# The score tile of a chunked scan keeps its 128 time columns in another order

## The edit

A column of A used to stand for time step t = 16 w + l at place t. It now stands at place 8 l + w (WIDE = 8): steps that are 16 apart are neighbours. A masked copy of level h then writes runs of 8 h elements instead of h. To match, the score matmuls of levels below 16 read R with w innermost, a step of 16 elements; levels 2 and 4 do so in two matmuls of 64 columns where there was one of 128. ScalarE's copies write A in steps of 8 elements. PRODUCT reads R in the new order, and the copy to oT reads PSUM in it and restores the order of time. The masks are built in the new order, once.

```diff
     RECT = 16
+    WIDE = T // RECT
...
                     for c in range(KC):
                         for r in range(4):
                             at = slice(32 * r, 32 * r + 32)
-                            later = R[at, :, c, :].rearrange("p e (n two h) -> p e n two h", two=2, h=h)[:, :, :, 1, :]
-                            mm = nc.tensor.matmul(pS[:, r, c * P:c * P + P].rearrange("p (e n h) -> p e n h", e=2, h=h),
-                                                  kT[par][at, c, g * T:g * T + T], later, start=True, stop=True)
+                            if h in (1, RECT // 2):
+                                later = R[at, :, c, :].rearrange("p e (w n two h) -> p e w n two h", w=WIDE, two=2, h=h)[:, :, :, :, 1, :].rearrange("p e w n h -> p e (n h) w")
+                                mm = nc.tensor.matmul(pS[:, r, c * P:c * P + P].rearrange("p (e m w) -> p e m w", e=2, w=WIDE),
+                                                      kT[par][at, c, g * T:g * T + T], later, start=True, stop=True)
+                            elif h < RECT:
+                                for e in range(2):
+                                    later = R[at, e, c, :].rearrange("p (w n two h) -> p w n two h", w=WIDE, two=2, h=h)[:, :, :, 1, :].rearrange("p w n h -> p n h w")
+                                    mm = nc.tensor.matmul(pS[:, r, c * P + e * T // 2:c * P + (e + 1) * T // 2].rearrange("p (n h w) -> p n h w", h=h, w=WIDE),
+                                                          kT[par][at, c, g * T:g * T + T], later, start=True, stop=True)
+                            else:
+                                later = R[at, :, c, :].rearrange("p e (n two h) -> p e n two h", two=2, h=h)[:, :, :, 1, :]
+                                mm = nc.tensor.matmul(pS[:, r, c * P:c * P + P].rearrange("p (e n h) -> p e n h", e=2, h=h),
+                                                      kT[par][at, c, g * T:g * T + T], later, start=True, stop=True)
...
-                        nc.tensor.matmul(pS[:, 0, c * T:c * T + T], s0_wide[:, c, :, :].rearrange("p q j -> p (q j)"), R[:, 0, c, :],
+                        nc.tensor.matmul(pS[:, 0, c * T:c * T + T], s0_wide[:, c, :, :].rearrange("p q j -> p (q j)"), R[:, 0, c, :].rearrange("p (w l) -> p l w", w=WIDE),
...
                         rows = slice(2 * h * b, 2 * h * b + h)
-                        ins = nc.scalar.activation(A[rows, :, 2 * h * b + h:2 * h * b + 2 * h],
-                                                   pS[rows, :, :].rearrange("p r (q t) -> p (r q) t", t=T // 2)[:, :, b * h:b * h + h], ACT.Copy)
+                        w, first = h // RECT, (2 * b + 1) * (h // RECT)
+                        ins = nc.scalar.activation(A[rows, :, :].rearrange("p q (l w) -> p q w l", w=WIDE)[:, :, first:first + w, :],
+                                                   pS[rows, :, :].rearrange("p r (q t) -> p (r q) t", t=T // 2)[:, :, b * h:b * h + h].rearrange("p q (w l) -> p q w l", w=w),
+                                                   ACT.Copy)
...
-                    nc.scalar.activation(oT[:, :], pS[:, 0, :], ACT.Copy).then_inc(*S_.emptied["act"].up())
+                    nc.scalar.activation(oT[:, :].rearrange("p (c w l) -> p c w l", c=KC, w=WIDE), pS[:, 0, :].rearrange("p (c l w) -> p c w l", c=KC, w=WIDE),
+                                         ACT.Copy).then_inc(*S_.emptied["act"].up())
...
-                    nc.vector.copy_predicated(A[:, :, :].rearrange("p q (n two h) -> p q n two h", two=2, h=h)[:, :, :, 1, :],
-                                              masks[h][:, :].bitcast(U32).rearrange("p (n h) -> p n h", h=h).unsqueeze(1).to_broadcast([P, NH, T // (2 * h), h]),
-                                              pS[:, :, :].rearrange("p r (q n h) -> p (r q) n h", n=T // (2 * h), h=h)).then_inc(*S_.emptied["dve"].up())
+                    runs = RECT // (2 * h)
+                    nc.vector.copy_predicated(A[:, :, :].rearrange("p q (n two m) -> p q n two m", two=2, n=runs)[:, :, :, 1, :],
+                                              masks[h][:, :].bitcast(U32).rearrange("p (n m) -> p n m", n=runs).unsqueeze(1).to_broadcast([P, NH, runs, h * WIDE]),
+                                              pS[:, :, :].rearrange("p r (q n m) -> p (r q) n m", n=runs, m=h * WIDE)).then_inc(*S_.emptied["dve"].up())
```

More of the change, by code:

```diff
@@ L1815, in _ @@
                     pool.wait_ge(masks_set.sem, masks_set.seen)
-                    view = mask[:, :].rearrange("p (n h) -> p n h", h=h)
-                    nc.gpsimd.affine_select(view, view, [[-2 * h * sign, T // (2 * h)], [0, h]], ALU.is_ge, 0.0, base=base, channel_multiplier=sign)\
+                    view = mask[:, :].rearrange("p (n h w) -> p n h w", h=h, w=WIDE)
+                    nc.gpsimd.affine_select(view, view, [[-2 * h * sign, RECT // (2 * h)], [0, h], [-RECT * sign, WIDE]], ALU.is_ge, 0.0, base=base, channel_multiplier=sign)\
                         .then_inc(*masks_set.up())
```

## The computation

```python
# r, k, v, w: [b, 128, 32, 16] each; s0: [b, 32, 16, 16]; u: [32, 16]
def step(s, rkvw):
    r_t, k_t, v_t, w_t = rkvw
    a = k_t[..., :, None] * v_t[..., None, :]
    out = jnp.einsum('bhi,bhij->bhj', r_t, u * a + s)
    s = a + w_t[..., :, None] * s
    return (s, out)
_, out = jax.lax.scan(step, s0, rkvw)
...
og = out.reshape(b, l, h, s_)      # then a group norm, a gate, Wo, and a feed-forward part
```

## Where the time went without the edit

| | |
|---|---|
| time, median of 3 runs | 1442.64 us (1440.27 to 1443.06) |
| time of the profiled execution | 1428.39 us |
| its span, slowest core | 1426.6 us (cores: 1418.4 to 1426.6) |
| TensorE busy | 1275.1 us, 89% |
| VectorE busy | 936.7 us, 66% |
| ScalarE busy | 585.9 us, 41% |
| GpSimd busy | 672.5 us, 47% |
| 1110 to 1160 us of the span | TensorE 34.97 of 50 us busy, VectorE 30.99, ScalarE 15.63, GpSimd 18.14 |

### One profiled run, no edit

One profiled execution on the slowest core, in us unless ns is written; L12 is line 12 of the kernel. 1 busy time (PEld: TensorE's weight loads), 2 busy tenths in 40 slices (PEclk: granted clock), 3 DMA queues, 4 the chain that ended last, 5 costly groups with the idle time before them and its releaser, 6 DMA issues. The chain is left out here.

```text
span 1426.6 us, 26217 instructions; the slowest of 8 cores (1418.4 to 1426.6 us)
## 1 busy us (share of the span) xinstructions
PE 1275.1 (89%) x10532; PEld 911.9 (64%) x10532; DVE 936.7 (66%) x1029; ACT 585.9 (41%) x1187; POOL 672.5 (47%) x431
## 2 busy tenths in 40 slices
PE   3799999999999999999999996487877767799998
PEld 2677677777777767777777764265565544556665
DVE  3788888888888888888888874142644574633411
ACT  2345555555555555555455544211232422322310
POOL 0466666666666666666656654113446341212110
PEclk9899999999999999999999999687888978899999
DMA  5210210110110111011020012064100122300000
GB/s 170 64 64 31 79 63 16 64 49 17 63 64 27 39 64 49 16 64 49 16 68 16 18 54 93 0 222 154 41 1 1 50 84 87 138 30 1 1 15 15
DMA packets 41639, 76.94 MB, mean 54 GB/s; under 512 B 5616, under 2 KB 14064, under 8 KB 40880
## 3 DMA queue, kind: packets, MB, share of 16 engines
q1 hardware_dynamic: 41520, 75.27, 15.9%
HBM read 68.96 MB, written 6.29 MB: 53 GB/s over the span
## 5 line engine op out<-in xcount | busy, mean ns | idle before, releaser
L838 POOL TENSOR_TENSOR a_S<-a_S,a_negmax 128x2048 f32<-128x2048 f32 x64 | 243.8, 3810 | 214.2 <-DVE a_negmax L737 214.2
L733 DVE SCALAR_TENSOR_TENSOR a_S<-a_pS,s_Wfr 128x2048 f32<-128x2048 f32 x64 | 145.9, 2280 | 12.1 <-PE a_pS L492 12.0
L629 ACT ACTIVATE a_probsT<-a_pR 128x512 f32<-128x512 f32 x256 | 133.4, 608 | 39.4 <-PE a_pR L502 38.9
L737 DVE TENSOR_REDUCE a_negmax<-a_S 128x16 f32<-128x2048 f32 x64 | 146.3, 2286 | 2.2
L684 ACT ACTIVATE a_f<-a_pS,a_nmax 128x512 f32<-128x512 f32 x128 | 86.2, 686 | 114.8 <-DVE a_nmax L813 114.8
L502 PE MATMUL a_pR<-a_ident,a_S 128*128 128x128 f32 x1024 | 128.5, 279 | 3.4 <-POOL a_S L838 2.1
L502 PEld LDWEIGHTS a_pR<-a_ident,a_S 128*128 128x128 f32 x1024 | 114.0, 143 | 21.6 <-issue 14.4
L847 POOL TENSOR_TENSOR a_f<-a_f,a_fden 128x2048 f32<-128x2048 f32 x32 | 115.2, 3600 | 17.8 <-DVE a_fden L816 17.8
L779 DVE RECIPROCAL a_rec<-a_pR 128x256 f32<-128x256 f32 x64 | 112.0, 1749 | 12.8 <-PE a_pR L516 11.8
L813 DVE TENSOR_REDUCE a_nmax<-a_pS 128x4 f32<-128x2048 f32 x32 | 73.3, 2291 | 34.9 <-PE a_pS L584 34.9
L694 ACT ACTIVATE a_fT<-a_pR 128x512 f32<-128x512 f32 x128 | 70.1, 605 | 48.8 <-PE a_pR L592 48.8
(11 more groups left out here) (308 smaller groups left out, 2857.7 us busy)
## 6 DMA issues: line engine op xcount, KB each, us to landing
s_Wfk<-x_T SPq DMA_DIRECT2D x16, 512.0 KB, 4.5
a_xl<-x SPq DMA_DIRECT2D x32, 256.0 KB, 2.8
a_cl<-ctx SPq DMA_DIRECT2D x32, 256.0 KB, 3.3
s_Wfk<-ctx_T SPq DMA_DIRECT2D x8, 512.0 KB, 3.5
s_Wfr<-ctx_T SPq DMA_DIRECT2D x8, 512.0 KB, 3.5
t_fc_w<-L_xattn_fc_w SPq DMA_DIRECT2D x1, 4096.0 KB, 18.2
s_Wfr<-mask_Bx1xSxS_ff SPq DMA_DIRECT2D x16, 128.0 KB, 4.4
t_proj_w<-L_xattn_proj_w SPq DMA_DIRECT2D x2, 1024.0 KB, 21.4
```

The source lines that it names most:

```text
L629: nc.scalar.activation(probsT[n % 2][:, at:at + 4, :], bank.rearrange("p (h t) -> p h t", h=4), ACT.Exp).then_inc(*emptied["act"].up())
L733: nc.vector.scalar_tensor_tensor(out=S[n % 2][:, :, :], in0=pS[:, :, :].rearrange("p r (h t) -> p (r h) t", t=T), scalar=float(HD) ** -0.5 ...
L737: nc.vector.tensor_reduce(negmax[n % 2][:, :], S[n % 2][:, :, :], AX.X, ALU.max, negate=True).then_inc(*max_found.up())
L838: nc.gpsimd.tensor_tensor(S[n % 2][:, :, :], S[n % 2][:, :, :], negmax[n % 2][:, :].unsqueeze(2).to_broadcast([P, RH, T]), ALU.add)\
```

## Forecast, written ahead of the run

The prediction took the third layer's scan chain, TensorE to VectorE or ScalarE and back, as the bound. About 13 us off shorter copies minus 7 us for split matmuls gave 6 us faster, 1437 us, range 1426 to 1458.

## On the chip

The edit cost 1.6% of the run time.

The changed kernel took 1467.57 us (median of 4 runs, 1457.67 to 1481.71) against 1442.85 us before (median of 4 runs, 1440.27 to 1563.39): a ratio of 1.0156, 95% interval 1.0099 to 1.0212, so about 22 us slower. The profiled execution took 1462.36 us, its slowest core, core 0, 1460.6 us.

A forecast was written before the change was run, and what follows sets the result against it.

The forecast's parts named there:

- The copies of the first two levels drop to 2.4 us: Third-layer scans, VectorE: 8 slow masked copies fall from about 4.7 to about 2.4 us, saving 19 us.
- Some 13 us of it come off the path: Scans: TensorE's eight waits behind masked copies sum to 15.2 us; cutting each by at most 2.37 takes off about 13.
- The split costs 0.8 us a level: Levels 2 and 4 on TensorE: 64 weight loads instead of 32 add some 0.8 us, 6 to 7 over 8 levels.
- A step of 16 in TensorE's reads costs nothing: TensorE's score matmuls: reading R with a step of 16 adds 0 us, as a step of 2 cost nothing.
- ScalarE's copies are unchanged by a step of 8: ScalarE's copies into A: writing single elements 8 apart leaves the fifth level's 2.39 us unchanged.
- The rival: Scans: narrow strides double ScalarE's and TensorE's costs; 1451 us with TensorE's alone, about 1465 with both; slower given 0.34.

## Review

### Why the prediction was wrong

The forecast was 6 us faster, 1437 us; the kernel became about 22 us slower, 1467.57 us, outside the range of 1426 to 1458. The main cause is that the new column order makes TensorE's reads of R cost more than VectorE's copies gain. The loss lies in the scans, the stretch from the first masked copy to the last sum into o; its length here is the median of cores 4 to 7. With TensorE's new reads alone put into the kernel before, the scans took 199.7 us instead of 178.2; with those reads alone taken out of the changed kernel, they took 182.1 instead of 202.4, and the whole kernel was 0.3% slower than before. ScalarE's stepped writes are the second cause.

| part, put in alone | scans, us | against 178.2 before |
|---|---|---|
| masked copies in long runs | 167.6 | -10.6 |
| ScalarE's writes in steps of 8 | 192.4 | +14.2 |
| TensorE's reads, split and stepped | 199.7 | +21.5 |
| of that: the split of levels 2 and 4 | 189.2 | +11.0 |
| all, the change | 202.4 | +24.2 |

The single parts add to 25.1 us (-10.6 + 14.2 + 21.5) where the change cost 24.2. Each length is that of one profiled execution; the spans of the same cores, over 4 to 8 runs of each kernel, moved by -10.0, +15.2 and +23.0 us.

Point by point:

- *The copies of the first two levels drop to 2.4 us, 19 us of VectorE's time.* Right: 57.0 us became 38.7 for the 16 copies.
- *Some 13 us of it come off the path, as TensorE's waits for the copies get shorter.* The size was near, the account only half right: alone the copies gave 10.6 us. On core 5 TensorE's idle time in the scans fell by 6.1 us only, because with the copies short it waited 10.2 us for GpSimd's update of kT, where it had waited 3.3 us before. The sum had capped each wait by the copy's gain and not by the next engine in line. The other 4.7 us came from TensorE's busy time, at a granted clock of 0.89 instead of 0.85, which the prediction did not count; that the total came near 13 us is in part luck.
- *The split costs 0.8 us a level through doubled weight loads, 6 to 7 us.* This term was sized too small: a split level cost 1.0 us more at the full clock (a granted clock of 1.00; 2.16 us for 1.17), and the split alone made the scans 11.0 us longer. Some of these levels follow a wait and run at a granted clock of 0.50, and there the split costs more: the same split level took 3.87 us where the unsplit one took 2.09. The weight loads doubled as forecast, 0.98 us for 32 and 2.02 us for 64; no run separates them from a fixed cost of each matmul.
- *A step of 16 in TensorE's reads costs nothing.* This step failed, and it rested on a row with a step of 2. At the full clock a level read with step 16 took 2.00 us for 1.19, the product with the state 1.99 for 1.13. Over 8 levels and 4 products, all taken at the full clock, that is 8 x 0.81 + 4 x 0.86 = 9.9 us; the scans show 21.5 - 11.0 = 10.5 us.
- *ScalarE's copies are unchanged by a step of 8.* This step failed too: 588, 1010 and 1872 ns became 1085, 2019 and 3885 ns, 24 us in all, of which 14.2 us reached the end of the scans.
- *The rival, both strides cost a doubling, about 1465 us.* This is what happened, and its time was within 3 us of the measured one; the prediction gave a slower kernel a chance of 0.34, though it named no row with a long step at full speed on either engine. Its time came close by errors that cancel: it charged split levels for the split and again for the step, 1.7 us in all where they cost 1.05 at the full clock, and left out the product with the state and the levels at a lower clock.

The Trainium skill's page "SBUF — State Buffer" (section "Door 1: The DMA port swizzle", on the lines of the memory) says that the memory has 16-byte lines, that full bandwidth needs at least two hits per line, and that four-byte elements can thus be stepped by up to four for free. By that rule the writes with a step of 8 elements and the reads with a step of 16, which touch a line once, are slow, and the trace agrees: 3885 ns for 1872, and 2.00 us for 1.19. The masked copies differ from it: with runs of 2 elements, two in each line, they still took 4.72 us against 2.38 us for runs of 4, and the measurement decides.

TensorE's clock took part, but is not the main cause. On core 4 the granted clock over the scans was 0.85 before and 0.84 after, and the scans still took 200.5 us instead of 178.2, with 19.4 us more of busy time on TensorE (138.66 to 158.09); the split, the steps and the product at the full clock make 18.3 (8 x 0.81 + 8 x 1.05 + 4 x 0.86). On core 0 the clock fell from 0.86 to 0.78, the busy time rose by 30.5 us, and the scans took 206.8 us. Why it fell on some cores and not on others is open. On core 5 it was 0.82 with TensorE's reads alone, 0.83 with ScalarE's writes alone, 0.86 with all but ScalarE's writes, and 0.89 with the masked copies alone, where the kernel before had 0.85. The clock does not set their order: ScalarE's writes alone and TensorE's reads alone had nearly the same one, and scans of 192.4 and 199.7 us.

### What to carry to other kernels

A layout that makes one engine's accesses contiguous can make another's strided: list every reader and writer of the tile, and price each at its new step before counting the gain. A row with a short step says nothing of a long one. Where matmuls are short, splitting one for the sake of an access pattern doubles the weight loads, and these can last nearly as long as the matmuls themselves (2.02 of 2.16 us here); that cost sits on the chain whenever the next engine waits for the result. When one engine's copies get shorter, look for what the waiting engine will wait for next: here it was GpSimd, and it took back 6.9 us.

### What the runs showed of the hardware that was not expected

- VectorE's masked copy of 2048 elements takes the same 4.7 us for runs of 1 and 2 elements and the same 2.4 us for runs of 4, 8, 16 and more: nothing lies between.
- ScalarE's copies double when they write with a step of 8 elements (588 to 1085 ns for 512 elements), but its copy to oT, which reads PSUM with the same step and writes runs, stayed at 0.60 us.
- In TensorE's levels the step and the split do not add: 2.00 us with the step alone, 2.16 us with the split alone, 2.22 us with both, against 1.17 to 1.19 us with neither. These are at the full clock. At a granted clock of 0.50 the step cost next to nothing (2.11 us with it, 2.09 without), while the split cost 1.8 us (3.87 us for 2.09).
